# Decoder layer on 8 cores: the first head group projected in whole float32 instead of from split pairs

## The chip, the cores and the metric

The program runs on the 8 cores of one Trainium2 chip. Each core computes 2 of the 16 sequences, with all weights, and no core talks to another. A time is that of the slowest core in device microseconds. The engines of a core are TensorE (PE, with its weight loads PEld), VectorE (DVE), ScalarE (ACT), GpSimd (POOL) and SyncE (SP), which issues all transfers.

## The reference, cut to what matters

One decoder layer over x of 16 x 128 x 256 in float32: attention with 16 heads of 128 and rotary positions, a second mixing stage with a context, and a feed-forward part of 8 experts, each followed by a layer norm. The change touches the projections of the first four heads.

```python
q = jnp.einsum('btm,hmd->bthd', x, w_aq)      # m = 256, 16 heads, d = 128
k = jnp.einsum('btm,hmd->bthd', x, w_ak)
v = jnp.einsum('btm,hmd->bthd', x, w_av)
q, k = _rope(q), _rope(k)
s = jnp.einsum('bihd,bjhd->bhij', q, k) / D_HEAD
p = jax.nn.softmax(s - INF_APPROX * mask, axis=-1)
r = jnp.einsum('bhid,hdm->bim', jnp.einsum('bhij,bjhd->bhid', p, v), w_ao)
x = _layernorm(x + r)
```

## The kernel before

Every engine has its program written out as a list of calls, in the order in which it runs them; they meet in semaphores. The 16 heads go in four groups of four (`HEADS_AT_ONCE`). x comes transposed, 256 features as two blocks of 128 partitions, 2 sequences of 128 tokens as 256 columns.

**Split pairs.** A float32 operand w is split as hi = w rounded to the type float32r, and lo = w - hi. A product is then hi x hi + lo x hi + hi x lo, three products of float32r. `set_hi(name)` waits for the transfer `raw_in[name]` and makes hi, `set_lo(name)` subtracts; both run on the engine in whose list they stand. raw and lo share their place in memory. Names are a kind, a head group and for group 0 a piece: `q0a` is head 0, `q0b` head 1, `q0c` heads 2 and 3 of q; `v0` is v of all four heads.

**The path of a head.** `project_qk(n)` on TensorE makes q and k of head n for both sequences in one of two PSUM banks, and from n = 2 on waits for `scale(n - 2)`. `swap(n)` on ScalarE copies it with its halves exchanged (two copies) to `swp`, `scale(n)` on VectorE multiplies by the cosines (in `consts`) into `rot`, `times_sin(n)` on GpSimd multiplies `swp` by the sines, and `rotate(n)` on VectorE adds. `project_v(hg, b)` makes v of a group for a sequence, `copy_v` takes it out. When four heads are rotated, `scores(0)` follows. `make_kv(step)` on GpSimd, in the list behind `times_sin(3)`, makes a part of the products of the second stage out of `ctxT`, and waits for both `ctxT` and `x_tok`. `wake()` runs 11 products of zeros on TensorE before anything has landed.

**Transfers.** All stand in SyncE's list: xT, v0, q0a, k0a, q0b, q0c, k0b, k0c, consts, q1, k1, ctxT, v1, the first piece of toe, x_tok. After these, `k2` and `q2` wait for `qk_projected` to be 4, since they take the buffers of group 0. The weights of q and k lie in memory as partition, block, then the columns of all four heads, so a piece of one head is two runs of 512 bytes in each partition.

Of the kernel before, what the change touches and what calls it, by code (L numbers as in the profile page):

```python
# [71 lines left out]
SPLIT_NAMES = ["q0a", "q0b", "q0c", "k0a", "k0b", "k0c", "v0", "o0"]  # L72
# [39 lines left out]
def program(nc, xT_d, x_d, ctxT_d, w_q, w_k, w_v, w_o, toe_d, gu_d, down_d, consts_d, out):  # L112
# [6 lines left out]
    xT_hi, xT_lo, xT_raw = keep.split("xT", [P, BLK, LOCAL, SEQ])  # L119
# [74 lines left out]
    raw_in, hi_set, lo_set = ({n: semaphore(f"{s}_{n}") for n in SPLIT_NAMES} for s in ("raw_in", "hi_set", "lo_set"))  # L194
# [48 lines left out]
    with block:  # L243
        @block.sync
        def _(sp):
            def load(name):
# [74 lines left out]
        def _(pe):  # L321
# [12 lines left out]
            def project_qk(n):  # L334
# [560 lines left out]
        def _(dve):  # L895
# [188 lines left out]
            set_hi("v0")  # L1084
            set_hi("q0a")
            set_lo("q0a")
            set_lo("k0a")
            set_lo("q0b")
            set_hi("k0b")
            set_lo("k0b")  # L1090
            set_hi("k0c")
            set_lo("k0c")
# [127 lines left out]
        def _(pool):  # L1220
# [154 lines left out]
```

## Time and profile before

| | |
|---|---|
| median of 3 runs | 143.79 us (143.78 to 145.02) |
| span of the profiled execution, slowest core (core 5) | 141.8 us |
| span of the other cores | 138.9 to 140.9 us |
| VectorE busy | 118.9 us, 84% of the span |
| TensorE busy | 112.2 us, 79% |
| GpSimd busy | 82.1 us, 58% |
| chain of waits | VectorE 55%, TensorE 22%, transfers 5% |
| read from memory | 15.09 MB |

The profiled execution's own time is not listed apart; the median of the runs is 2.0 us above its span. Times in the views count from the span's start.

### The profile page before, as it was taken

The numbers are of one execution on the slowest core, as the hardware profiler recorded it, in microseconds if no ns is written. First come the engines' busy times: TensorE is split into PE (matmuls) and PEld (weight loads), VectorE is DVE, ScalarE is ACT, GpSimd is POOL, SyncE is SP. The second block draws the span as 40 slices with busy tenths as digits, with TensorE's granted clock in tenths as the row PEclk, the third lists the DMA queues.
The fourth block names the chain that finished last, engine by engine and source line by source line (L and its number), as shares of the span: only waits on it lengthen the run. The fifth ranks groups of instructions, "written<-read, shape, count | busy, mean of one in ns | idle before, by whom it ended". The sixth has DMA issues, their size and how long they took to land.

```text
span 141.8 us, 2264 instructions; the slowest of 8 cores (138.9 to 141.8 us)
## 1 busy us (share of the span) xinstructions
PE 112.2 (79%) x748; PEld 102.3 (72%) x748; DVE 118.9 (84%) x248; ACT 75.4 (53%) x180; POOL 82.1 (58%) x85
## 2 busy tenths in 40 slices
PE   7727999996983999889576896998197869699970
PEld 7617998795864999779555785997095748688960
DVE  0179499999999999999999999669997799847572
ACT  3104689684979199595680798654041342234600
POOL 0055347969999999999799094559401870100011
PEclk9999999999997799999999999999959999999997
DMA  3989933999999100607932000000000000000002
GB/s 86 198 186 333 341 154 44 348 354 275 250 314 383 47 0 0 185 0 200 393 95 94 0 0 0 7 0 0 0 5 0 0 2 0 0 0 0 5 0 74
DMA packets 9179, 15.50 MB, mean 109 GB/s; under 512 B 592, under 2 KB 5840, under 8 KB 9168
## 3 DMA queue, kind: packets, MB, share of 16 engines
q1 hardware_dynamic: 9168, 15.36, 35.1%
q8 instruction: 6, 0.10, 0.3%
q14 instruction: 5, 0.04, 0.1%
HBM read 15.09 MB, written 0.26 MB: 108 GB/s over the span
## 4 chain that ended last, share of the span: by engine, by line
DVE 55%; PE 22%; issue 10%; DMA 5%; ACT 3%; POOL 2%; POOLq 0%; SPq 0%; DVEq 0%; ACTq 0%
DVE rot L923 7%; DVE toe L952 6%; DMA wv_raw<-in_w_v 5%; DVE u L1019 5%; DVE z L999 5%; DVE rot L915 4%; DVE prob L933 4%; DVE oT_lo L943 3%; DVE gu_hi L899 3%; DVE wq_lo L904 2%; PE bank L352 2%; PE bank L502 2%; PE bank L356 2%; DVE wk_lo L904 2%; PE bank L349 2%
## 5 line engine op out<-in xcount | busy, mean ns | idle before, releaser
L1231 POOL TENSOR_TENSOR swp<-swp,consts 128x512 f32<-128x512 f32 x16 | 24.0, 1510 | 6.2 <-ACT swp L705 6.2
L923 DVE TENSOR_TENSOR rot<-rot,swp 128x512 f32<-128x512 f32 x16 | 18.1, 1147 | 0.1
L1246 POOL TENSOR_TENSOR kv<-ctxT 128x128 f32<-128x128 f32 (+7 forms) x32 | 16.2, 539 | 0.0
L1236 POOL TENSOR_TENSOR prob<-prob,rinv 128x512 f32<-128x512 f32 x8 | 10.0, 1254 | 9.5 <-DVE rinv L939 9.5
L704 ACT COPY swp<-bank 64x512 f32<-64x512 f32 x16 | 9.3, 584 | 9.3 <-DVE rot L923 5.5
L718 ACT ACTIVATE prob<-prob,nmax 128x128 f32<-128x128 f32 x32 | 12.5, 396 | 3.3 <-DVE nmax L933 3.3
L404 PE MATMUL bank<-probT,v 128*128 128x128 f32 x64 | 9.6, 298 | 3.9 <-DVE oT_lo L943 3.2
L380 PE MATMUL bank<-rot 128*128 128x128 f32 x64 | 8.9, 281 | 4.7 <-DVE rot L923 2.6
L915 DVE TENSOR_TENSOR rot<-bank,consts 128x512 f32<-128x512 f32 x16 | 10.8, 678 | 2.1 <-ACT swp L705 2.1
L1254 POOL TENSOR_TENSOR rstd_x<-var_x,half_neg 128x1 f32<-128x1 f32 x4 | 2.2, 552 | 17.5 <-DVE var_x L972 17.5
L380 PEld LDWEIGHTS bank<-rot 128*128 128x128 f32 x64 | 7.8, 191 | 6.1 <-DVE rot L923 3.2
L404 PEld LDWEIGHTS bank<-probT,v 128*128 128x128 f32 x64 | 8.5, 208 | 4.3 <-issue 3.4
L349 PE MATMUL bank<-xT_hi,wq_hi 128*128 128x256 f32 x32 | 8.0, 336 | 3.6 <-DVE wq_hi L899 2.9
L734 ACT CAST oT_hi<-bank 128x512 fp32r<-128x512 f32 x8 | 4.7, 588 | 11.1 <-PE bank L404 11.1
L952 DVE SCALAR_TENSOR_TENSOR toe<-consts,toe 128x128 f32<-128x128 f32 x16 | 10.3, 693 | 0.0
L422 PE MATMUL bank<-wo_both,oT_hi 128*128 128x256 f32 x64 | 10.3, 307 | 0.0
L442 PE MATMUL bank<-kv,toe 128*128 128x144 f32 x32 | 8.1, 339 | 2.5 <-issue 2.5
L502 PE MATMUL bank<-gu_hi,x2T_hi 128*128 128x512 f32 (+2 forms) x22 | 8.0, 370 | 1.9 <-DVE h L1065 1.4
L349 PEld LDWEIGHTS bank<-xT_hi,wq_hi 128*128 128x128 f32 x32 | 5.8, 214 | 5.1 <-DVE wq_hi L899 3.2
L1224 POOL TENSOR_TENSOR wv_lo<-wv_raw,wv_hi 128x1024 fp32r<-128x1024 f32 x2 | 4.8, 2376 | 8.0 <-DVE wv_hi L899 8.0
L705 ACT COPY swp<-bank 64x512 f32<-64x512 f32 x16 | 9.3, 579 | 0.2
L1254 POOL TENSOR_TENSOR rstd_out<-var_out,half_neg 128x1 f32<-128x1 f32 x2 | 1.2, 598 | 13.7 <-DVE var_out L972 13.7
(129 smaller groups left out, 363.5 us busy)
## 6 DMA issues: line engine op xcount, KB each, us to landing
wv_raw<-in_w_v SPq DMA_DIRECT2D x4, 512.0 KB, 7.9
wo_raw<-in_w_o SPq DMA_DIRECT2D x4, 512.0 KB, 8.4
gu_raw<-in_gu SPq DMA_DIRECT2D x4, 512.0 KB, 9.3
wq_raw<-in_w_q SPq DMA_DIRECT2D x3, 512.0 KB, 6.7
wk_raw<-in_w_k SPq DMA_DIRECT2D x3, 512.0 KB, 5.4
toe<-in_toe SPq DMA_DIRECT2D x2, 640.0 KB, 5.7
toe<-in_toe SPq DMA_DIRECT2D x2, 384.0 KB, 9.3
down_raw<-in_down SPq DMA_DIRECT2D x1, 640.0 KB, 5.8
```

Source lines behind the costliest of these rows:

```text
L349: nc.tensor.matmul(to, hi[:, k], x_hi[:, k], start=k == 0, stop=False)
L380: mm = nc.tensor.matmul(to, rotated_of(i, "q", j), rotated_of(i, "k", j), start=True, stop=True)
L404: mm = nc.tensor.matmul(ps_o[:, at], v[hg % RING][b][:, at], probT[i % 2][:, at], start=True, stop=True)
L422: nc.tensor.matmul(ps_r[b], oT[i % 2][0][:, j * P:(j + 1) * P], both[:, j, a], start=first and j + a == 0, stop=False)
L502: nc.tensor.matmul(to, x2T[b][0][:, k], gu_hi[:, k, cols], start=k == 0, stop=False)
L718: e = nc.scalar.activation(prob[i % 2][:, j], prob[i % 2][:, j], ACT.Exp, bias=nmax[i % 2][:, j:j + 1], scale=-1.0, accum_out=rsum[i % 2][ ...
L915: nc.vector.tensor_tensor(to, view(ps_qk[n % 2], 2 * LOCAL, SEQ), cos.unsqueeze(1).to_broadcast([P, 2 * LOCAL, SEQ]), ALU.mult).then_inc(s ...
L923: nc.vector.tensor_tensor(to, to, swp[n % 2], ALU.add).then_inc(rotated, 1)
L952: nc.vector.scalar_tensor_tensor(out=diagonal, in0=ident, scalar=skip[:, g:g + 1], in1=diagonal, op0=ALU.mult, op1=ALU.add).then_inc(toe_s ...
L1231: nc.gpsimd.tensor_tensor(s, s, sin.unsqueeze(1).to_broadcast([P, 2 * LOCAL, SEQ]), ALU.mult).then_inc(sin_set, 1)
L1236: nc.gpsimd.tensor_tensor(p, p, r, ALU.mult).then_inc(normed, 1)
L1246: m = nc.gpsimd.tensor_tensor(to[:, :, :, j:j + n], src[:, :, :, i:], src[:, :, :, i:i + 1].to_broadcast([P, KV_GROUPS, BLK * LOCAL, n]), ...
```

## The change

Group 0 is no longer split. TensorE multiplies the raw float32 weights with the raw float32 x, one product in place of three, for q, k and v of the first four heads. It waits for the transfers themselves (`raw_in`) instead of `hi_set` and `lo_set`. The calls `set_hi` and `set_lo` for q0a to q0c, k0a to k0c and v0 leave the lists of VectorE, ScalarE and GpSimd. x is still split for the later groups, and `xT_raw` gets a place of its own, as it must outlive `xT_lo`. The wait for `xT_lo` moves to head 4. The q and k weights of all groups are laid out as partition, head, block, columns, so that a piece of one head is one run of 1 KB in each partition, and `q0c` one of 2 KB. SyncE issues q0a, k0a, q0b, k0b and consts ahead of v0. On ScalarE `copy_v(0, 0)` goes ahead of `set_hi("q1")`, on VectorE `rotate(1)` ahead of `set_lo("q1")`.

```diff
@@ x and the weights in memory
-    xT_hi, xT_lo, xT_raw = keep.split("xT", [P, BLK, LOCAL, SEQ])
+    xT_hi, xT_lo = (keep(f"xT_{n}", [P, BLK, LOCAL, SEQ], F32R) for n in ("hi", "lo"))
+    xT_raw = keep("xT_raw", [P, BLK, LOCAL, SEQ])
...
-        for n in "qkv":
-            part[n, i] = keep.split(f"w{n}{i}", [P, BLK, WIDE])
+        for n in "qk":
+            part[n, i] = keep.split(f"w{n}{i}", [P, HEADS_AT_ONCE, BLK, HEAD_DIM])
+        part["v", i] = keep.split(f"wv{i}", [P, BLK, WIDE])
@@ SyncE
             sp.dma_start(xT_raw, xT_d).then_inc(xT_in, 16)
-            load("v0")
             load("q0a")
             load("k0a")
             load("q0b")
+            load("k0b")
+            sp.dma_start(consts, consts_d).then_inc(consts_in, 16)
+            load("v0")
             load("q0c")
-            load("k0b")
             load("k0c")
-            sp.dma_start(consts, consts_d).then_inc(consts_in, 16)
             load("q1")
@@ TensorE, project_qk
+                    if hg == 0:
+                        pe.wait_ge(raw_in[name + "abcc"[j]], 16)
+                        if n == 0:
+                            pe.wait_ge(xT_in, 16)
+                        for k in range(BLK):
+                            mm = nc.tensor.matmul(to, whole[:, k], x[:, k], start=k == 0, stop=k == BLK - 1)
+                        continue
                     pe.wait_ge(hi_set[name], 1)
@@ TensorE, project_v
-                pe.wait_ge(lo_set[f"v{hg}"], 1)
+                pe.wait_ge(lo_set[f"v{hg}"], 1) if hg else pe.wait_ge(raw_in["v0"], 16)
...
+                    else:
+                        mm = nc.tensor.matmul(ps_v, xT_raw[:, k, b], whole[:, k], start=k == 0, stop=k == BLK - 1)
@@ ScalarE
             set_xT_hi()
-            set_hi("k0a")
-            set_hi("q0b")
-            set_hi("q0c")
             swap(0)
             swap(1)
+            copy_v(0, 0)
             set_hi("q1")
-            copy_v(0, 0)
@@ GpSimd
-            set_lo("v0")
-            set_lo("q0c")
             times_sin(0)
@@ the weights' layout
+    def by_head(w):
+
+        w = w.reshape(HEAD_GROUPS, HEADS_AT_ONCE, BLK, P, HEAD_DIM)
+        return w.transpose(0, 3, 1, 2, 4)
```

How TensorE's list begins shows in the next two pieces. Before, from the wake products to the second half of head 0 (bank2), with wq0_hi and wq0_lo the pair of q:

```order
L332 MATMUL bank7<-zeros_86 128x128 x11
L349 MATMUL bank2<-xT_hi_51,wq0_hi_56 128x256 x2
L352 MATMUL bank2<-xT_hi_51,wq0_lo_57 128x256 x2
L356 MATMUL bank2<-xT_lo_52,wq0_hi_56 128x256 x2
L349 MATMUL bank2<-xT_hi_51,wk0_hi_59 128x256 x2
L352 MATMUL bank2<-xT_hi_51,wk0_lo_60 128x256 x2
L356 MATMUL bank2<-xT_lo_52,wk0_hi_59 128x256 x2
```

After, from the same place to the first batch of v (bank4), with the semaphores waited for:

```order
L342 MATMUL bank7<-zeros_86 128x128 x10
L360 MATMUL bank2<-xT_raw_53,wq0_raw_58 128x256 [waits xT_in,raw_in_q0a]
L360 MATMUL bank2<-xT_raw_53,wq0_raw_58 128x256
L360 MATMUL bank2<-xT_raw_53,wk0_raw_61 128x256 [waits xT_in,raw_in_k0a]
L360 MATMUL bank2<-xT_raw_53,wk0_raw_61 128x256
L360 MATMUL bank3<-xT_raw_53,wq0_raw_58 128x256 [waits raw_in_q0b]
L360 MATMUL bank3<-xT_raw_53,wq0_raw_58 128x256
L360 MATMUL bank3<-xT_raw_53,wk0_raw_61 128x256 [waits raw_in_k0b]
L360 MATMUL bank3<-xT_raw_53,wk0_raw_61 128x256
L386 MATMUL bank4<-wv0_raw_64,xT_raw_53 128x512 [waits raw_in_v0]
```

Three products of a pair have become one of whole float32, and the waits are for transfers.

VectorE's list before, from behind the lower part of x to the first `rotate` (L899 is `set_hi`, L904 `set_lo`, L915 `scale`, L923 `rotate`):

```order
L899 CAST wv0_hi_62<-wv0_raw_64 128x1024
L899 CAST wq0_hi_56<-wq0_raw_58 128x2x128
L904 TENSOR_TENSOR wq0_lo_57<-wq0_raw_58,wq0_hi_56 128x2x128
L904 TENSOR_TENSOR wk0_lo_60<-wk0_raw_61,wk0_hi_59 128x2x128
L904 TENSOR_TENSOR wq0_lo_57<-wq0_raw_58,wq0_hi_56 128x2x128
L899 CAST wk0_hi_59<-wk0_raw_61 128x2x128
L904 TENSOR_TENSOR wk0_lo_60<-wk0_raw_61,wk0_hi_59 128x2x128
L899 CAST wk0_hi_59<-wk0_raw_61 128x2x256
L904 TENSOR_TENSOR wk0_lo_60<-wk0_raw_61,wk0_hi_59 128x2x256
L915 TENSOR_TENSOR rot_87<-bank2,consts_49 128x512
L915 TENSOR_TENSOR rot_87<-bank3,consts_49 128x512
L923 TENSOR_TENSOR rot_87<-rot_87,swp0_90 128x512
```

And after, from the same place (L917 is `set_lo`, L928 `scale`, L936 `rotate`):

```order
L928 TENSOR_TENSOR rot_87<-bank2,consts_49 128x512
L928 TENSOR_TENSOR rot_87<-bank3,consts_49 128x512
L936 TENSOR_TENSOR rot_87<-rot_87,swp0_90 128x512
L936 TENSOR_TENSOR rot_87<-rot_87,swp1_91 128x512
L917 TENSOR_TENSOR wq1_lo_66<-wq1_raw_67,wq1_hi_65 128x1024
L928 TENSOR_TENSOR rot_87<-bank2,consts_49 128x512
L917 TENSOR_TENSOR wk1_lo_69<-wk1_raw_70,wk1_hi_68 128x1024
```

The nine splits of group 0 are gone, and `rotate(1)` stands ahead of the lower part of q1.

## Rows read from the trace of the kernel before

**Rows 1.** The page, VectorE's busy tenths in 40 slices of the span

```profile
DVE  0179499999999999999999999669997799847572
```

**Rows 2.** Span and granted clock of cores 0, 3 and 5

```profile
core 0: 139.9 us, clock 0.932
...
core 3: 139.2 us, clock 0.948
...
core 5: 141.8 us, clock 0.970
```

**Rows 3.** Timeline of GpSimd on core 5; columns: start us, us, engine, line

```profile
23.37 1.46 POOL L1231 TENSOR_TENSOR swp<-swp,consts 128x512 f32<-128x512 f32 x1 [0.77 <-ACT swp L705]
24.79 3.21 POOL L1246 TENSOR_TENSOR kv<-ctxT 128x128 f32<-128x128 f32 x8
```

**Rows 4.** Timeline of GpSimd on cores 0 and 3, `make_kv(0)`

```profile
22.79 3.21 POOL L1246 TENSOR_TENSOR kv<-ctxT 128x128 f32<-128x128 f32 x8
...
21.75 3.22 POOL L1246 TENSOR_TENSOR kv<-ctxT 128x128 f32<-128x128 f32 x8
```

**Rows 5.** Timeline of VectorE on core 5

```profile
8.04 0.69 DVE L899 CAST wv_hi<-wv_raw 128x1024 fp32r<-128x1024 f32 x1 [2.23 <-DMA wv_raw<-in_w_v]
...
8.97 2.47 DVE L904 TENSOR_TENSOR wq_lo<-wq_raw,wq_hi 128x256 fp32r<-128x256 f32 x1
...
29.35 1.68 DVE L923 TENSOR_TENSOR rot<-rot,swp 128x512 f32<-128x512 f32 x1
```

**Rows 6.** Timeline of ScalarE on core 5

```profile
4.46 0.62 ACT L696 CAST xT_hi<-xT_raw 128x512 fp32r<-128x512 f32 x1 [2.45 <-DMA xT_raw<-in_xT]
10.66 0.41 ACT L692 CAST wk_hi<-wk_raw 128x256 fp32r<-128x256 f32 x1 [5.57 <-DMA wk_raw<-in_w_k]
...
22.71 0.58 ACT L705 COPY swp<-bank 64x512 f32<-64x512 f32 x1
23.32 1.05 ACT L692 CAST wv_hi<-wv_raw 128x1024 fp32r<-128x1024 f32 x1
```

**Rows 7.** Timeline of TensorE on core 5

```profile
1.05 5.06 PE L332 MATMUL bank<-zeros 128*128 128x128 f32 x22 [1.05 <-DVE zeros L1076]
...
18.22 0.39 PE L349 MATMUL bank<-xT_hi,wq_hi 128*128 128x256 f32 x2
...
19.64 0.40 PE L349 MATMUL bank<-xT_hi,wq_hi 128*128 128x256 f32 x2
...
35.19 1.10 PE L404 MATMUL bank<-probT,v 128*128 128x128 f32 x8
36.05 0.48 PE L324 MATMUL bank<-wv_hi,xT_hi 128*128 128x512 f32 x1
```

**Rows 8.** Core 0 by stretches; last three columns: granted clock, DMA share, GB/s

```profile
5.00:9.00 4.00, 0.62 (x6) 0.42 (x4) 3.27 (x3) 0.41 (x1) 2.34 (x1) 0.92 0.72 163
9.00:12.00 3.00, 2.95 (x13) 2.95 (x14) 2.35 (x5) 1.02 (x2) 1.03 (x1) 0.50 1.04 364
12.00:18.00 6.00, 6.00 (x35) 5.64 (x34) 4.33 (x7) 4.05 (x7) 2.90 (x3) 0.73 0.97 277
```

**Rows 9.** SyncE's issues on core 5, of q1, k1 and x_tok

```profile
6.47 0.43 SPq L267 DMA_DIRECT2D wq_raw<-in_w_q  x1
6.94 0.92 SPq L267 DMA_DIRECT2D wk_raw<-in_w_k  x1
...
10.19 0.67 SPq L294 DMA_DIRECT2D x_tok<-in_x  x1
```

**Rows 10.** The same three: count, KB each, us from issue to landing

```profile
wq_raw<-in_w_q SPq DMA_DIRECT2D x1, 512.0 KB, 9.0
...
wk_raw<-in_w_k SPq DMA_DIRECT2D x1, 512.0 KB, 9.8
...
x_tok<-in_x SPq DMA_DIRECT2D x1, 256.0 KB, 10.6
```

**Rows 11.** Timeline of TensorE on core 0, its first product

```profile
9.05 0.80 PE L349 MATMUL bank<-xT_hi,wq_hi 128*128 128x256 f32 x2 [3.44 <-DVE wq_hi L899]
```

More of the change, by code:

```diff
@@ L68 @@
 DOWN_PIECES = [slice(0, 4), slice(4, EXPERTS + 1)]
-SPLIT_NAMES = ["q0a", "q0b", "q0c", "k0a", "k0b", "k0c", "v0", "o0"]
+WHOLE_NAMES = ["q0a", "q0b", "q0c", "k0a", "k0b", "k0c", "v0"]
+SPLIT_NAMES = ["o0"]
 SPLIT_NAMES += [t + str(hg) for hg in range(1, HEAD_GROUPS) for t in "qkvo"]
@@ L193, in program @@
     toe_in = [semaphore(f"toe_in{i}") for i in range(len(TOE_LOADS))]
[L194 removed]
+    raw_in = {n: semaphore(f"raw_in_{n}") for n in WHOLE_NAMES + SPLIT_NAMES}
+    hi_set, lo_set = ({n: semaphore(f"{s}_{n}") for n in SPLIT_NAMES} for s in ("hi_set", "lo_set"))
     zeros_set, xT_hi_set, xT_lo_set, const_set = (semaphore(n) for n in ("zeros_set", "xT_hi_set", "xT_lo_set", "const_set"))
@@ L217, in view, with heads_of @@
         return t.rearrange(f"p ({' '.join(names)}) -> p {' '.join(names)}", **dict(zip(names, shape)))
+    def heads_of(i):
+        return {"a": slice(0, 1), "b": slice(1, 2), "c": slice(2, HEADS_AT_ONCE)}.get(i[-1], slice(0, HEADS_AT_ONCE))
     def weights(name):
         kind, i = name[0], name[1:]
-        if kind in "qkv":
-            cols = {"a": slice(0, P), "b": slice(P, 2 * P), "c": slice(2 * P, WIDE)}.get(i[-1], slice(0, WIDE))
-            return [w[:, :, cols] for w in part[kind, int(i[0]) % W_BUFS]]
+        if kind == "v":
+            return part[kind, int(i) % W_BUFS]
+        if kind in "qk":
+            return [w[:, heads_of(i)] for w in part[kind, int(i[0]) % W_BUFS]]
         if kind == "o":
@@ L247, in load @@
                 kind, i = name[0], name[1:]
-                if kind in "qkv":
-                    cols = {"a": slice(0, P), "b": slice(P, 2 * P), "c": slice(2 * P, WIDE)}.get(i[-1], slice(0, WIDE))
-                    src = {"q": w_q, "k": w_k, "v": w_v}[kind][int(i[0])][:, :, cols]
+                if kind == "v":
+                    src = w_v[int(i)]
+                elif kind in "qk":
+                    src = {"q": w_q, "k": w_k}[kind][int(i[0])][:, heads_of(i)]
                 elif kind == "o":
@@ L339, in project_qk @@
                     pe.wait_ge(scaled, n - 1)
-                x_hi, x_lo = (w.rearrange("p k b t -> p k (b t)") for w in (xT_hi, xT_lo))
+                x_hi, x_lo, x = (w.rearrange("p k b t -> p k (b t)") for w in (xT_hi, xT_lo, xT_raw))
                 for a, t in enumerate("qk"):
-                    name = f"{t}{hg}" + ("" if hg else "abcc"[j])
+                    name = f"{t}{hg}"
                     to = ps_qk[n % 2][:, a * LOCAL * SEQ:(a + 1) * LOCAL * SEQ]
-                    hi, lo = (w[:, :, j * P:(j + 1) * P] for w in part[t, hg % W_BUFS][:2])
+                    hi, lo, whole = (w[:, j] for w in part[t, hg % W_BUFS])
+                    if hg == 0:
[5 more added lines that the diff above has]
+                        continue
                     pe.wait_ge(hi_set[name], 1)
-                    if n == 0:
-                        pe.wait_ge(xT_hi_set, 1)
+                    if n == HEADS_AT_ONCE:
+                        pe.wait_ge(xT_lo_set, 1)
                     for k in range(BLK):
@@ L1083, in _ @@
             set_xT_lo()
[L1084 to L1092, printed above, removed]
             scale(0)
@@ L1095, in _ @@
             rotate(0)
+            rotate(1)
             set_lo("q1")
-            rotate(1)
             scale(2)
```

11 lines of the change are left out of this document (4 added, 7 removed).

## The prediction

> **What bounds the kernel now.** First the busy time in slices: VectorE is busy for 84% of the span, more than any other, and each slice of 3.5 us from 18 us to 88 us is at nine tenths or more [rows 1]. Of the chain of waits it holds 55%. So taking work off an engine helps only where it lets that long run begin earlier. The next view is the table of cores beside their timelines [rows 2, 3, 4], because the eight cores run the same program and differ only in how fast their first transfers and TensorE's clock were. The reader is to compare two numbers of each core: when GpSimd starts its first `make_kv`, and the span. On core 5 it starts at 24.79 and the span is 141.8, a difference of 117.0 us; on core 0 it is 139.9 - 22.79 = 117.1, on core 3 139.2 - 21.75 = 117.5. Over all eight cores, of which three are shown, the difference lies between 117.0 and 117.6. What core 5 lost in the first 25 us it never won back, and what core 3 was ahead it never lost. **The span is that start plus 117 us**, at least for starts from 21.75 to 24.79.
>
> The reason that this instruction is the marker stands in the same rows: `make_kv(0)` starts when `times_sin(3)` ends (23.37 + 1.46), runs 3.2 us, and `times_sin(4)` follows; VectorE's `rotate(4)`, which needs its product, starts at 29.35 [rows 3, 5], 4.56 us after `make_kv(0)` started.
>
> The third view is the front itself on core 5. xT lands at 4.46, v0 at 8.04, k0a at 10.66 [rows 5, 6]. TensorE wakes with zero products until 6.1 [rows 7]. The lower part of q0a is a subtraction that takes 2.47 us on VectorE, as GpSimd works beside it on v0 [rows 5], and TensorE waits for it until 11.5. Then it runs at the lower level of its clock. Core 0 shows the clock: granted 0.92 on average between 5 and 9, 0.50 (1.2 GHz) between 9 and 12, 0.73 over 12 to 18 [rows 8]. 0.92 of 4 us means that the low level began 0.64 us before 9, near 8.4, and 0.73 of 6 us that it lasted to 15.2.
>
> **The change, part by part.** The sum is made for core 5, the slowest, against its span of 141.8 us. The median of the runs is 143.79, so 2.0 us lie outside the span; I add them at the end.
>
> *The split of head group 0 goes.* VectorE loses nine instructions (order of VectorE), ScalarE three, GpSimd two. They all stand before `scale(0)`, so nothing else is hidden under them. They are worth what the chain from landing to `qk_projected` loses, which is worked out below. `set_xT_lo` stays, and has until the fifth head to be ready: nothing. `set_lo("q1")` now stands behind `rotate(1)`; `rotate(1)` is ready long before q1: nothing.
>
> *The products get dearer.* A head was twelve float32r products: 19.64 - 18.22 = 1.42 us at the high level. Four whole products of 128 columns take 36.05 - 35.19 = 0.86 us [rows 7], so 0.215 for 128 columns and 0.43 for 256. A head is now four of them at 256 columns, 1.72 us; a batch of v is two at 512, also 1.72 where it was 1.40. Six such blocks cost 6 x 0.3 = +1.8 us at the high level. At the low level each takes 3.4 us.
>
> *The transfers change places.* How many KB are ahead of a load decides when it lands. On core 5: 256 KB by 4.46, 768 by 8.04, 1024 by 10.66, 2572 (q1) by 6.47 + 9.0 = 15.5, k1 by 6.94 + 9.8 = 16.7, x_tok by 10.19 + 10.6 = 20.8 [rows 5, 6, 9, 10]. q1 and all behind it keep their place. On the same curve, k0a (now 512 KB) lands at 6.3, k0b (768) at 8.0, consts (1036) at 10.7, v0 (1548) at 12.3, q0c and k0c (2060) by 13.9.
>
> *The chain.* TensorE: head 0 from 6.3 to 8.0, head 1 to 9.7; then it waits for v0, now 512 KB behind its old place: batch 0 of v 12.3 to 14.0; head 2 (k0c is there at 13.9) to 15.7; head 3 to 17.4; v of batch 1 to 19.1. ScalarE: a cast of 1024 columns takes 1.05 and a pair of `swap` copies 1.18 [rows 6]. `set_hi("q1")` 15.5 to 16.55, `swap(2)` to 17.75, `set_hi("k1")` to 18.8, `swap(3)` to 20.0. GpSimd: `times_sin(3)` takes 1.5, so `make_kv(0)` can start at 21.5. x_tok, for which it waits too, is there at 20.8. So the **start moves from 24.79 to 21.5, 3.3 us**. The dearer products are hidden: head 3 is done 1.4 us before ScalarE comes to it, because ScalarE is held by the landings of q1 and k1. If that cover went, up to 1.8 us would come back. What is late next is x_tok, only 0.7 us behind. On core 0, with earlier landings, x_tok near 20.6 sets the start, 2.2 us before its 22.79, span 137.7. So core 5, or one like it, stays the slowest.
>
> 21.5 + 117.0 = 138.5 span, + 2.0 = **140.5 us**.
>
> *The layout.* q0a, k0a, q0b and k0b were two runs of 512 bytes in each partition and are now one of 1 KB; q0c and k0c one of 2 KB. Nothing prices that alone. Between 5 and 9 us, as those pieces moved, core 0 took 163 GB/s, and 364 between 9 and 12 [rows 8]. Bounds: if the runs are the whole cause, the 0.6 MB of that stretch would take 1.8 us instead of 4, 2.2 us saved; at the other end they move at the rate that v0, in 4 KB runs, had on core 5 (512 KB in 8.04 - 4.46 = 3.6 us, 146 GB/s), and 0.4 us is lost. I take 0, since that row shows long runs as slow as the short ones behind them.
> The Trainium skill (DMA: Bandwidth & Descriptors, Specifications) puts the least transfer for full rate at 512 bytes. By that rule the old runs were long enough and the layout gives nothing, so the time stays 140.5; by the rate of the rows at its best end it would be near 139. What no run here shows yet is the same pieces in both layouts.
>
> **The rivals.** *The clock falls in the wait for v0.* Between head 1 and v0 TensorE would idle from 9.7 to 12.3, 2.6 us. On core 0 it sat idle for 3.44 us before 9.05, so since 5.6, when the clock fell near 8.4, 2.8 us later [rows 8, 11]. That is too close to exclude. It then stayed low for 6.1 us after work came back at 9.05. Here: v of batch 0 until 15.7, head 2 until 18.8 (2.7 us at the low level, the rest at the high), head 3 20.5, `swap(3)` 21.7, `times_sin(3)` 23.2: 23.2 + 117.0 + 2.0 = 142.2. With a low stretch of 3.5 us it is 141.4. Against it: TensorE goes from its wake products straight into head 0, and the wait may be shorter.
>
> *The transfers come sooner.* If the longer runs lift the rate, q1, k1 and x_tok land about 1.5 us earlier, and the start goes to 20.0: 139.0. For it speaks the 163 against 364 GB/s, against it v0's own rate.
>
> *The gain is given back.* Starts below 21.75 are outside what the eight cores show. If something later, a toe or an o load or GpSimd's queue, lies at a fixed time, the start of core 3 is the best that counts, and if it lies a little before core 5's, all is lost: 143.8. Against it: core 3 ran 3 us before core 5 to the end, and the loads of group 2 are released by `qk_projected`, so they move with the work.
>
> *Slower.* TensorE stays at the low level through all of group 0: 6.3 + 5 x 3.4 = 23.3 for head 3, 26.7 for v, and head 4 at 28.2; `swap(4)` 29.4, `times_sin(4)` 30.9, and `rotate(4)` starts at 30.9, not 29.35: 141.8 + 1.6 + 2.0 = 145.4. It decides once head 3 ends later than 24.8 - 1.5 - 1.2 = 22.1. For it: the clock was low on core 0 for 6.8 us, and whole float32 gives it dearer work [rows 8]. Against: core 5's heads went by in 1.42 us from 18.2 on, after 7 us of steady products [rows 7].
>
> **How the numbers follow.** The forecast as worked out 0.43; the clock falls 0.28; transfers sooner 0.13; given back 0.09; slower 0.07. The likeliest gives 140.5. The range 139.0 to 142.7 takes in the sooner transfers and the fallen clock, and leaves out the last two. A measurement of this kernel tells about 1% (1.4 us) from no change. Faster by more than that, below 142.35: 0.43 + 0.13 + nearly all of the clock's case, 0.25, gives 0.81; slower 0.06; the same 0.13.
>
> **What would show it.** Right: `make_kv(0)` of the slowest core near 21.5, its span 117 us later; head 0 directly behind the wake products; ScalarE's `swap(3)` behind `set_hi("k1")`, not behind TensorE; head 0 at 1.7 us. Wrong if `make_kv(0)` starts early and the difference grows beyond 117.6 (given back), if the granted clock is 0.5 around 12 us, or if v0 lands much off 12.3. The weakest steps are the landing curve, since it differs by over 2 us among the cores, and the clock.

## The result, and the profile after

The changed kernel takes 142.55 us (median of 20 runs, 141.29 to 145.16) beside 143.73 of the kernel before (20 runs). The ratio is 0.990, 95% interval 0.987 to 0.993: faster by 1.0%, where 2.3% was forecast. Some executions of every kernel come out slow, with cores of a die at a lower granted clock: medians here are of all executions, ratios and their intervals of the others alone. The profiled execution took 141.70 us with a span of 139.8 on core 5, so 1.9 us lie outside.

The page of the changed kernel, VectorE's slices, against [rows 1], and the spans and mean granted clock of cores 0 and 5, against [rows 2]:

```profile
DVE  0101589999999999999999997769996799847572
```

```profile
core 0: 139.7 us, clock 0.955
...
core 5: 139.8 us, clock 0.951
```

The long run of nines begins one slice later than before, at 21 us in place of 17.7, and is 18 slices long in place of 20, as VectorE's busy time fell from 118.9 to 111.7 us. So the slices do not show whether the front got earlier; GpSimd's start does. The other six spans are 136.9 to 139.1.

GpSimd on core 5, then on cores 0 and 1, `make_kv(0)`, against [rows 3, 4]:

```profile
21.38 1.30 POOL L1235 TENSOR_TENSOR swp<-swp,consts 128x512 f32<-128x512 f32 x1 [0.99 <-ACT swp L721]
22.64 3.21 POOL L1250 TENSOR_TENSOR kv<-ctxT 128x128 f32<-128x128 f32 x8
...
22.20 3.21 POOL L1250 TENSOR_TENSOR kv<-ctxT 128x128 f32<-128x128 f32 x8
...
22.37 1.68 POOL L1250 TENSOR_TENSOR kv<-ctxT 128x128 f32<-128x128 f32 x5 [2.36 <-DMA x_tok<-in_x]
```

The rule of the marker held: 139.8 - 22.64 = 117.2 on core 5, 139.7 - 22.20 = 117.5 on core 0. Nothing is given back later. But the start moved by 2.15 us on core 5, where 3.3 was forecast, and by 0.6 on core 0, where 2.2 was.

TensorE on core 5 from its wake products on, against [rows 7]:

```profile
1.05 5.06 PE L342 MATMUL bank<-zeros 128*128 128x128 f32 x22 [1.05 <-DVE zeros L1089]
5.91 1.41 PE L360 MATMUL bank<-xT_raw,wq_raw 128*128 128x256 f32 x4
9.79 1.82 PE L360 MATMUL bank<-xT_raw,wk_raw 128*128 128x256 f32 x4 [2.47 <-DMA wk_raw<-in_w_k]
11.40 1.91 PE L360 MATMUL bank<-xT_raw,wq_raw 128*128 128x256 f32 x4
...
17.61 1.03 PE L360 MATMUL bank<-xT_raw,wq_raw 128*128 128x256 f32 x4
...
19.34 2.12 PE L386 MATMUL bank<-wv_raw,xT_raw 128*128 128x512 f32 x4
```

```profile
9.00:12.00 3.00, 2.21 (x6) 1.81 (x7) 0.00 (x0) 0.35 (x1) 0.00 (x0) 0.68 1.00 389
```

Head 0 begins right behind the zeros. Then TensorE waits for k0a until 9.79, and works at the lower level (the last row is core 5 from 9 to 12 us; its last three columns are granted clock, 0.68, DMA share and GB/s): from 9.79 to 11.40 the four products of k take 1.61, nearly twice the 0.86 of later ones. A head at the high level is 19.34 - 17.61 = 1.73 us (1.72 forecast).

ScalarE on core 5, then its cast of q1 on core 0, against [rows 6]:

```profile
3.41 0.62 ACT L712 CAST xT_hi<-xT_raw 128x512 fp32r<-128x512 f32 x1 [1.39 <-DMA xT_raw<-in_xT]
...
16.09 0.59 ACT L728 COPY v<-bank 128x512 f32<-128x512 f32 x1 [0.54 <-PE bank L386]
16.79 1.05 ACT L708 CAST wq_hi<-wq_raw 128x1024 fp32r<-128x1024 f32 x1
17.86 0.58 ACT L720 COPY swp<-bank 64x512 f32<-64x512 f32 x1
...
19.06 1.05 ACT L708 CAST wk_hi<-wk_raw 128x1024 fp32r<-128x1024 f32 x1
20.13 0.58 ACT L720 COPY swp<-bank 64x512 f32<-64x512 f32 x1
...
16.37 1.04 ACT L708 CAST wq_hi<-wq_raw 128x1024 fp32r<-128x1024 f32 x1 [2.11 <-DMA wq_raw<-in_w_q]
```

From `set_hi("q1")` on these rows follow the forecast chain step for step, 1.3 us late from its first link on. SyncE's issue of q1 on core 5 (start, length), and the loads with count, KB each and us from issue to landing, against [rows 9, 10]:

```profile
5.84 0.59 SPq L277 DMA_DIRECT2D wq_raw<-in_w_q  x1
```

```profile
wq_raw<-in_w_q SPq DMA_DIRECT2D x1, 512.0 KB, 10.9
...
x_tok<-in_x SPq DMA_DIRECT2D x1, 256.0 KB, 12.9
```

q1 landed at 5.84 + 10.9 = 16.7, not 15.5. On core 5 ScalarE was itself busy with `copy_v(0, 0)` until 16.68, behind the late k0a and the low clock, so there either delay alone gives this start. On core 0 ScalarE sat idle for 2.11 us until q1 came.

What slowed the transfers shows first in core 0's stretches. First a stretch of the kernel before that was not shown, the one ahead of [rows 8]; then the changed kernel:

```profile
2.00:5.00 3.00, 3.00 (x16) 3.00 (x15) 0.00 (x0) 0.63 (x2) 0.00 (x0) 1.00 0.85 261
```

```profile
2.00:5.00 3.00, 3.00 (x16) 3.00 (x15) 0.29 (x1) 0.64 (x2) 0.00 (x0) 1.00 0.82 111
5.00:9.00 4.00, 2.60 (x12) 1.83 (x11) 0.40 (x1) 0.00 (x0) 0.00 (x0) 1.00 0.83 177
9.00:12.00 3.00, 2.86 (x13) 2.17 (x12) 0.69 (x1) 1.62 (x3) 0.86 (x1) 1.00 1.06 379
```

The DMA engines are as busy from 2 to 5 us (0.82 to 0.85) and move 111 GB/s, not 261. That is 0.45 MB behind after 3 us, worth 1.2 us at 379 GB/s. But the bytes alone do not explain q1. On core 0 it landed at 16.4 where it had been 6.21 + 7.5 = 13.7 before, 2.7 us later. And core 5, from the start to 12 us, before and then after:

```profile
0.00:12.00 12.00, 6.36 (x26) 5.78 (x27) 4.78 (x7) 3.03 (x5) 2.65 (x6) 1.00 0.73 175
```

```profile
0.00:12.00 12.00, 8.47 (x32) 7.54 (x33) 0.86 (x2) 2.26 (x3) 0.30 (x5) 0.92 0.69 212
```

By 12 us core 5 had 2.5 MB in place of 2.1, and q1 still came 1.2 us later. Over the eight cores it landed at 13.2 to 15.5 before and at 13.8 to 16.7 now. That the front is slow is shown; how its loss is passed on to q1 is not.

### The profile page after: what moved, and what is told of

Same layout as the page of the kernel before. It is cut to its first block, busy times and chain, and to the rows that moved or that the text cites. A ratio compares the mean times of both kernels' runs of the same rounds, so it can differ in the third digit from the quotient of the medians.

```text
span 139.8 us, 2210 instructions; the slowest of 8 cores (136.9 to 139.8 us)
## 1 busy us (share of the span) xinstructions
PE 112.9 (81%) x728; PEld 101.3 (72%) x728; DVE 111.7 (80%) x239; ACT 74.2 (53%) x177; POOL 78.0 (56%) x83
## 3 DMA queue, kind: packets, MB, share of 16 engines
q1 hardware_dynamic: 8400, 15.36, 36.0%
## 4 chain that ended last, share of the span: by engine, by line
DVE 48%; PE 32%; issue 7%; DMA 6%; POOL 2%; ACT 2%; SPq 1%; POOLq 0%; DVEq 0%; ACTq 0%
DVE rot L936 8%; DMA wk_raw<-in_w_k 6%; PE bank L360 6%; DVE toe L965 6%; DVE u L1032 5%; DVE z L1012 5%; PE bank L396 4%; DVE prob L946 3%; DVE rot L928 3%; PE bank L386 3%; DVE gu_hi L912 2%; PE bank L518 2%; DVE oT_lo L956 2%; PE bank L420 2%; PE bank L519 2%
## 5 line engine op out<-in xcount | busy, mean ns | idle before, releaser
L1235 POOL TENSOR_TENSOR swp<-swp,consts 128x512 f32<-128x512 f32 x16 | 23.5, 1480 | 17.3 <-ACT swp L721 17.3
L928 DVE TENSOR_TENSOR rot<-bank,consts 128x512 f32<-128x512 f32 x16 | 10.8, 679 | 10.1 <-ACT swp L721 10.1
L936 DVE TENSOR_TENSOR rot<-rot,swp 128x512 f32<-128x512 f32 x16 | 17.9, 1140 | 0.1
L965 DVE SCALAR_TENSOR_TENSOR toe<-consts,toe 128x128 f32<-128x128 f32 x16 | 12.2, 812 | 0.0
L438 PE MATMUL bank<-wo_both,oT_hi 128*128 128x256 f32 x64 | 9.5, 290 | 0.0
L458 PE MATMUL bank<-kv,toe 128*128 128x144 f32 x32 | 7.3, 311 | 2.5 <-issue 2.5
L1258 POOL TENSOR_TENSOR rstd_out<-var_out,half_neg 128x1 f32<-128x1 f32 x2 | 1.2, 598 | 13.7 <-DVE var_out L985 13.7
L946 DVE CUSTOM_DVE_ANT_0 prob<-bank,consts 128x128 f32<-128x128 f32 x32 | 7.3, 283 | 1.7 <-PE bank L408 1.0
L438 PEld LDWEIGHTS bank<-wo_both,oT_hi 128*128 128x128 f32 x64 | 8.1, 189 | 0.0
L800 ACT ACTIVATE gate<-bank,probs 128x128 f32<-128x128 f32 x16 | 4.9, 371 | 6.0 <-PE bank L522 3.5
## 6 DMA issues: line engine op xcount, KB each, us to landing
toe<-in_toe SPq DMA_DIRECT2D x2, 384.0 KB, 10.9
```

What stands on the lines that cost most here:

```text
L438: nc.tensor.matmul(ps_r[b], oT[i % 2][0][:, j * P:(j + 1) * P], both[:, j, a], start=first and j + a == 0, stop=False)
L928: nc.vector.tensor_tensor(to, view(ps_qk[n % 2], 2 * LOCAL, SEQ), cos.unsqueeze(1).to_broadcast([P, 2 * LOCAL, SEQ]), ALU.mult).then_inc(s ...
L936: nc.vector.tensor_tensor(to, to, swp[n % 2], ALU.add).then_inc(rotated, 1)
L946: m = nc.vector.tensor_tensor_reduce(prob[i % 2][:, j], ps_s[:, j * P:(j + 1) * P], mask, -1.0 / HEAD_DIM, 3e38, ALU.add, ALU.min, nmax[i ...
L965: nc.vector.scalar_tensor_tensor(out=diagonal, in0=ident, scalar=skip[:, g:g + 1], in1=diagonal, op0=ALU.mult, op1=ALU.add).then_inc(toe_s ...
L1235: nc.gpsimd.tensor_tensor(s, s, sin.unsqueeze(1).to_broadcast([P, 2 * LOCAL, SEQ]), ALU.mult).then_inc(sin_set, 1)
```

## The experiments

Ratios are to the kernel before on the same chip. "Difference" is the span less the start of `make_kv(0)`, 117 us in both kernels.

**The old order of the transfers.** v0 goes ahead of q0a again, and consts behind k0c.

```diff
+            load("v0")
             load("q0a")
             load("k0a")
             load("q0b")
+            load("q0c")
             load("k0b")
-            sp.dma_start(consts, consts_d).then_inc(consts_in, 16)
-            load("v0")
-            load("q0c")
             load("k0c")
+            sp.dma_start(consts, consts_d).then_inc(consts_in, 16)
```

> The changed kernel with the old order of transfers: v0 ahead of the pieces of q0 and k0, consts behind them. All else as changed. Theory P (packets): from about 3.5 to 6.5 us a core finishes few packets whatever their size, so 4 KB packets of v0 carry four times what 1 KB pieces carry; with v0 back in that stretch some 1.4 MB are in by 9 us, as before the change (1.0 MB in the changed kernel on core 0), q1 lands at 14 to 15.5, x_tok near 20.6, make_kv(0) starts at 20.6 to 21.7, and the kernel is 0.5 to 1% faster than the changed one, ratio to before about 0.980 to 0.985. Theory B (only bytes count, as the prediction had it): q1 and x_tok land where they do in the changed kernel, head 0 starts 2 us later, and the ratio is 0.99 to 1.00.

Measured: 145.03 us, ratio 1.005 (1.000 to 1.009). Its first product and the stretches of core 5:

```profile
8.62 2.07 PE L360 MATMUL bank<-xT_raw,wq_raw 128*128 128x256 f32 x4 [3.08 <-DMA wq_raw<-in_w_q]
```

```profile
2.00:5.00 3.00, 3.00 (x17) 3.00 (x16) 0.69 (x1) 0.63 (x2) 0.00 (x0) 1.00 0.97 207
5.00:9.00 4.00, 0.92 (x6) 0.73 (x6) 0.00 (x0) 0.00 (x0) 0.00 (x0) 0.90 0.63 118
9.00:12.00 3.00, 2.94 (x7) 1.86 (x7) 0.00 (x0) 0.00 (x0) 0.00 (x0) 0.50 1.04 398
```

The ratio fits neither expectation. v0 moves fast, and the slow stretch goes to where the small pieces now are. q1 landed at 13.5 to 15.6 us over the cores, as early as before the change. TensorE idles 3 us for q0a and works at the lower level, 0.50. Without splits, but with the pieces still behind v0, nothing is gained.

**The old layout.** The weights lie as partition, block, columns of four heads again, in the new order of transfers.

```diff
-        "w_q": by_head(a["L0_attn_w_aq"]), "w_k": by_head(a["L0_attn_w_ak"]),
+        "w_q": by_group(a["L0_attn_w_aq"]), "w_k": by_group(a["L0_attn_w_ak"]),
```

> The changed kernel with the old layout of q and k: a piece of one head is two runs of 512 bytes in each partition again, not one of 1 KB. Order and whole float32 as changed. Theory P: twice the packets for the same bytes in the stretch where packets are slow, so k0b lands 1 us or more later and the kernel is 0.5 to 1% slower than the changed one, ratio to before 0.995 to 1.00. Theory S (stride: all cores read the same quarter of the addresses, as each piece is a quarter of every row): no difference, since it is the same quarter, ratio 0.99. Theory B: no difference either.

Measured: 142.86 us, ratio 0.993 (0.990 to 0.996), the same as the changed kernel. On core 5 k0a, and on core 7 x_tok:

```profile
7.53 1.13 PE L359 MATMUL bank<-xT_raw,wk_raw 128*128 128x256 f32 x4 [1.33 <-DMA wk_raw<-in_w_k]
...
25.52 1.63 POOL L1249 TENSOR_TENSOR kv<-ctxT 128x128 f32<-128x128 f32 x5 [3.19 <-DMA x_tok<-in_x]
```

k0a came 2.3 us sooner than in the changed kernel, though in runs of 512 bytes. But q1 landed later than there, at 16.1 to 18.7 us over the cores, and x_tok was late, waited for on four cores. So twice the run length does not move the first pieces faster, and what it does for the loads behind them leaves no clear difference in time. Both layouts have pieces with gaps between their runs.

**Pieces without gaps.** The q and k weights of group 0 are stored once more, each piece by itself; in the core's memory nothing changes, and the runs stay 1 and 2 KB.

```diff
+        "first": np.stack([w[:, h:h + 1] for h in (0, 1) for w in (q, k)]),
+        "second": np.stack([w[:, 2:] for w in (q, k)]),
...
+                    if name in ("q0a", "k0a", "q0b", "k0b"):
+                        src = first_d[("q0a", "k0a", "q0b", "k0b").index(name)]
+                    elif name in ("q0c", "k0c"):
+                        src = second_d[("q0c", "k0c").index(name)]
```

> The changed kernel, but each piece of q0 and k0 lies in memory as one block without gaps (128 KB, the two-head pieces 256 KB); packets stay 1 KB and 2 KB long, order and bytes are the same. Theory S (stride): the gaps are the cause of the slow start, k0a lands by 6 us instead of 6.7 to 9.8, and the kernel is 1% or more faster than the changed one, ratio to before near 0.98. Theory P (packets): nothing changes, 1 KB packets remain as slow, ratio 0.99.

Measured: 144.04 us, ratio 0.998 (0.994 to 1.003). TensorE on core 5, two stretches of core 0, and core 5's `make_kv(0)`, span and two stretches:

```profile
5.52 1.03 PE L364 MATMUL bank<-xT_raw,wq_raw 128*128 128x256 f32 x4
6.39 1.03 PE L364 MATMUL bank<-xT_raw,wk_raw 128*128 128x256 f32 x4
...
10.60 2.39 PE L390 MATMUL bank<-wv_raw,xT_raw 128*128 128x512 f32 x4 [1.46 <-DMA wv_raw<-in_w_v]
```

```profile
2.00:5.00 3.00, 3.00 (x20) 3.00 (x19) 0.42 (x1) 0.64 (x2) 0.00 (x0) 1.00 0.86 215
5.00:9.00 4.00, 3.63 (x18) 2.87 (x16) 0.27 (x1) 1.49 (x3) 0.00 (x0) 1.00 0.91 242
```

```profile
19.88 3.22 POOL L1254 TENSOR_TENSOR kv<-ctxT 128x128 f32<-128x128 f32 x8
...
core 5: 140.0 us, clock 0.822
...
12.00:18.00 6.00, 6.00 (x20) 4.22 (x19) 3.35 (x5) 4.33 (x7) 1.27 (x1) 0.81 0.97 305
...
34.00:90.00 56.00, 50.40 (x335) 47.16 (x334) 52.07 (x108) 38.19 (x99) 46.13 (x45) 0.81 0.34 110
```

The transfers now run at 215 and 242 GB/s, k0a is there by 6.39 (the forecast's 6.3), q1 lands at 12.8 to 14.4, and `make_kv(0)` starts at 19.88 on core 5, at 19.3 to 21.8 over the eight. **The gaps, not the length of the runs, had slowed the first pieces.** The Trainium skill (DMA: Bandwidth & Descriptors, Specifications) asks for at least 512 bytes in a transfer for full rate; all three layouts meet that, and the rows differ by a factor of two.

But the difference is 140.0 - 19.88 = 120.1: 3 us of gain were lost behind the marker. The granted clock was 0.81 from 12 us to the end, on core 0 after a fall below that (0.58 from 12 to 15).

**q0 and k0 whole.** Each is one transfer of 512 KB in runs of 4 KB, ahead of consts and v0.

```diff
-            load("q0a")
-            load("k0a")
-            load("q0b")
-            load("k0b")
+            load("q0")
+            load("k0")
```

> The changed kernel with q0 and k0 each in one transfer of 512 KB (4 KB runs): xT, q0, k0, consts, v0, q1 and so on. TensorE's first head waits for all of k0. Theory P (packets): in the stretch where packets are slow 4 KB packets bring the bytes of before, k0 lands at 7 to 9 us, no later than the piece k0a does now, and q1 to x_tok land 1 to 2 us earlier; make_kv(0) near 20.5 on all cores, ratio to before 0.975 to 0.985, so faster than the changed kernel. Theory S says the same here, since whole rows have no gaps. Theory B: k0 needs 1280 KB and lands at 9.5 to 11.5, head 0 is 1 to 2 us later, ratio 0.99 to 1.00.

Measured: 142.81 us over six runs that spread from 140.36 to 145.90, ratio 0.983 (0.976 to 0.990), from three of them. In the profiled one (143.32 us) cores 0 and 1 had the granted clock 0.81 to the end (spans 141.5 and 139.5, difference 120.4 to 120.6), the others lay at 136.7 to 139.6 with 117. The same two cases stand side by side in one execution.

**Split pairs with the new transfers.** The kernel before with the changed layout and order; the splits of v0, q0c and k0c stand behind `scale(1)`, `swap(1)` and `times_sin(1)`, since their data come later.

```diff
             set_lo("k0b")
-            set_hi("k0c")
-            set_lo("k0c")
             scale(0)
             scale(1)
+            set_hi("v0")
+            set_hi("k0c")
+            set_lo("k0c")
```

> The changed kernel with one part taken out: the first group is projected in split pairs again, as in the kernel before, while the layout of the weights by head and the new order of the transfers stay. Theory A (the gain was lost to the late first transfers, whole float32 itself takes some 3 us of split steps off the path): the first pieces land as in the changed kernel (swap of the first head at 8.5 to 10 us), ScalarE then does its set_hi steps on q1 and k1 behind more VectorE and GpSimd work, make_kv starts 0.5 to 2 us later than in the changed kernel, 143.3 to 144.5 us, a ratio to the kernel before of 0.995 to 1.005. Theory B (whole float32 costs as much in TensorE time and clock as it saves): make_kv starts no later than in the changed kernel, ratio 0.98 to 0.99. On the clock: if the whole float32 products are what brings the granted 0.81 after 18 us, this kernel shows 1.00 there; if the order of transfers does, 0.81 is still there.

Measured: 149.33 us, ratio 1.040 (1.036 to 1.043); `make_kv(0)` at 26.1 to 31.6. Both expectations missed. **The same with pieces without gaps:**

> As the run before it, with the pieces of the first q and k weights contiguous in memory too. The compact pieces gave the kernel with whole float32 an early start of make_kv (19.3 to 21.8 us) and a granted clock of 0.81 from 12 us to the end, which cost some 3 us behind it. Theory A (the whole float32 products bring the low clock): the granted clock is 1.00 behind 12 us, make_kv starts at 20 to 21.5 us, the stretch behind it is the 114 us of before, 140 to 141 us, a ratio of 0.975 to 0.985. Theory B (any early dense start on all cores at once brings it): 0.81 again to the end, stretch behind it 117 us, 143.5 to 144.5 us, a ratio of about 1.00.

Measured: 145.03 us, ratio 1.014 (1.011 to 1.017), `make_kv(0)` at 24.2 to 25.7, difference 117: later than either expectation had it. TensorE's wait for v on core 5:

```profile
15.82 0.80 PE L334 MATMUL bank<-wv_hi,xT_hi 128*128 128x512 f32 x1 [5.69 <-POOL wv_lo L1234]
```

With split pairs a late v0 has still to be split on VectorE and GpSimd, TensorE idles 5.7 us and its granted clock then is 0.50 from 15 to 18. So in these programs it is whole float32 that lets the new order pay. These two do not isolate its cost, since they add that wait. Split pairs that began as early, at 5.4 to 5.8 us, did not bring 0.81 to the end, but all eight cores also ran at the lower level from 15 to 18 us, so this does not single out whole float32 either.

**The kernel before with pieces without gaps.** Split pairs, old order.

> The kernel before (split pairs, old order of the transfers) with one thing changed: the weights of the first q and k group lie head by head in pieces contiguous in memory. If gaps between the pieces are what slows the first transfers in both kernels, the first products start at 5 to 6 us instead of 6 to 7.5, the transfers behind them are 0.5 to 1.5 us earlier, make_kv starts at 20.5 to 22 us, 141 to 142.5 us, a ratio of 0.98 to 0.99. If the transfers of before were limited by bytes and not by gaps, nothing moves: ratio 0.997 to 1.003. A granted clock of 0.81 to the end here would say that neither whole float32 nor the new order is needed for it.

Measured: 143.39 us, ratio 1.000 (0.998 to 1.002). On core 5 the first landings were some 1.5 us earlier and the lower part of q0a was ready by 9.96, but TensorE then ran at a granted 0.50 to 0.54 until 15 us; `make_kv(0)` at 21.1 to 23.7. Better pieces alone are worth nothing here.

**One wake product.** Pieces without gaps, and one product of zeros in place of eleven.

```diff
-WAKE_PRODUCTS = 11
+WAKE_PRODUCTS = 1
```

> The changed kernel with contiguous pieces of the first q and k weights, as in the run that showed 0.81 to the end, and with one wake product instead of eleven ahead of the first real product. Theory A (the low clock is the answer to how much TensorE does on all cores by about 12 us): with less work ahead the first products run at the lower level for a while, 1 to 2 us later, and the granted clock behind 12 us is 1.00, make_kv at 20.5 to 22.5 us, stretch behind it 114 us, 140.5 to 142 us, ratio 0.98 to 0.99. Theory B (it is a state of the chip that the early simultaneous start as such brings): 0.81 to the end as before, ratio 0.995 to 1.005.

Measured: **139.95 us, ratio 0.977 (0.974 to 0.980)**. TensorE, the stretches of core 5 and its span:

```profile
1.06 0.79 PE L346 MATMUL bank<-zeros 128*128 128x128 f32 x2 [1.06 <-DVE zeros L1093]
3.86 2.08 PE L364 MATMUL bank<-xT_raw,wq_raw 128*128 128x256 f32 x4 [2.00 <-DMA wq_raw<-in_first]
5.72 1.91 PE L364 MATMUL bank<-xT_raw,wk_raw 128*128 128x256 f32 x4
```

```profile
12.00:18.00 6.00, 6.00 (x23) 4.18 (x22) 4.06 (x5) 3.61 (x5) 1.77 (x2) 1.00 0.93 333
18.00:34.00 16.00, 15.18 (x99) 13.84 (x98) 15.68 (x29) 12.40 (x26) 13.69 (x15) 0.82 0.91 260
34.00:90.00 56.00, 47.59 (x341) 44.60 (x340) 52.05 (x112) 39.14 (x101) 46.77 (x46) 0.94 0.39 118
```

```profile
core 5: 137.8 us, clock 0.936
```

The ratio is better than either expectation had it. The real products start at 3.86 in the time of the lower level (1.86 us from q to k), and `make_kv(0)` at 20.75; difference 117.0. The column of the granted clock says 1.00 there, so this slow beginning shows only in the products' own times.

Four variants followed, to see what that result hangs on. **One wake product in the changed kernel:**

> The changed kernel with one wake product instead of eleven, nothing else. With contiguous pieces this step gave 139.95 us, with the granted clock 0.81 only from 18 to 34 us. Theory A (what is left to gain in the changed kernel is the late landing of its pieces): head 0 runs at the lower level while its pieces come late anyway, swap of the first head 0.5 to 2 us later, make_kv 0 to 1.5 us later, ratio 0.985 to 1.00. Theory B (the wake products themselves bring on the lower clock later and cost the changed kernel its gain): make_kv as in the changed kernel or earlier and no 0.81 after 18 us, ratio 0.975 to 0.982.

Measured: 144.18 us over six runs (140.98 to 145.36) beside 145.23 (143.04 to 147.72) of the kernel before, without an interval: undecided. `make_kv(0)` at 21.5 to 22.4, four cores waiting 0.4 to 1.1 us for x_tok. On four cores the difference is 120.0 to 120.4: on core 2 the granted clock was 1.00 until 60 us, 0.88 from 60 to 90 and 0.79 from there to 135. **One wake product, pieces without gaps, split pairs, old order:**

> The kernel before (split pairs, old order of the transfers) with contiguous pieces of the first q and k weights and one wake product instead of eleven. Theory A (the gain of the fastest run came from whole float32 in the new order of transfers, the pieces and the wake products only let it through): make_kv starts at 22.5 to 24 us as with eleven wake products, 143 to 144 us, ratio 0.995 to 1.01. Theory B (contiguous pieces and few wake products alone give it, whatever the first products are): make_kv at 20 to 21 us, 140 to 141 us, ratio 0.975 to 0.985.

Measured: 145.36 us beside the same 145.23, ratio 0.998 (0.994 to 1.002), `make_kv(0)` at 21.1 to 23.8. With split pairs in the old order neither helps, as the first theory had it. Cores 2 and 3 again have a difference of 120.4 and the low clock from 60 us on, with split pairs and one wake product. **Six wake products:**

> The changed kernel with contiguous pieces and six wake products, between the run with eleven (0.81 from 11 us to the end on all cores, 144.0 us) and the one with one (0.81 from 18 to 34 us only, 139.95 us). Theory A (how much TensorE has done when the real products come decides when the low clock begins): either the state of eleven (143.5 to 144.5 us) or that of one (139.5 to 140.5 us), and in the second case with a head 0 up to 1 us earlier; a mixture over cores or runs is the third outcome, 140.5 to 143.5 us, and the cores at 0.81 have a stretch of 117 us behind times_sin(4) beside 114 us of the others. Theory B (the difference of the two was chance of the chip): the clock of the cores has no relation to the number of wake products.

Measured: 143.53 us over six runs, no interval, the mixed outcome: in the profiled one four cores at 0.80 to 0.82, four at 0.94 to 0.98, three of these at 0.50 to 0.59 from 12 to 15 us. **q0 and k0 whole, one wake product:**

> The changed kernel with q0 and k0 as one transfer each (4 KB runs) and one wake product. With eleven, two cores of one die were at 0.81 to the end and set the time, the others had spans of 136.7 to 139.6 us. If one wake product keeps the clock up as with contiguous pieces, no core is at 0.81 behind 34 us, the spans are 137 to 139.5 us, 139.5 to 141.5 us, ratio 0.972 to 0.985; head 0 then starts at 6 to 7.5 us at the lower level, which costs 1 to 1.5 us on cores where ScalarE isn't waiting for q1. If the low clock comes anyway, 142 to 143.5 us, ratio 0.99 to 1.00.

Measured: 144.29 us, ratio 1.001 (0.995 to 1.007), slower than expected either way. The first product starts at 5.6 to 7.7, so late that the lower level of the clock delays `swap(0)`, now at 9.6 to 12.3 (8.6 to 11.2 with eleven).

**Eleven against one on one chip.** The runs with eleven and with one had been on different chips, so three were sent together.

> The changed kernel itself, as the yardstick of the two runs beside it on the same chip. Expected: as it was measured, 142 to 143 us, ratio 0.985 to 0.995, stretch behind times_sin(4) 114 us on undisturbed cores.

> The changed kernel with contiguous pieces of the first q and k weights and the eleven wake products of the original, beside the same with one (the next run) on one chip. Until now the two ran on different chips. Theory A (the number of wake products decides whether the granted clock stays at 0.81 to the end): 0.81 from about 12 us to the end on most cores and a stretch of 117 us here, 143 to 145 us, against 139.5 to 141 us of the next run. Theory B (the chip decided it): both give the same clock and the same time within 1 us.

> As the run before it, with one wake product. Theory A: stretch of 114 us behind times_sin(4), make_kv at 19 to 21 us, 139.5 to 141 us, ratio 0.972 to 0.982. Theory B: the same time as the run before it within 1 us, whichever it is.

Measured: the changed kernel 142.32 us, ratio 0.987 (0.979 to 0.994); pieces without gaps and eleven wake products 144.92, 1.009 (1.004 to 1.014); the same with one **140.21, 0.972 (0.965 to 0.978)**. It was not the chip. Counting each core of each execution on this chip, the mean granted clock was under 0.83 in 82 of 96 with eleven and in 6 of 56 with one; in the changed kernel in 4 of 48. With the earlier runs of the same kernels, on other chips, it is 164 of 192, 6 of 104 and 4 of 208.

The 0.81 is not all that eleven wake products cost with these pieces. The profiled execution with eleven (146.63 us), TensorE on core 0:

```profile
13.38 3.78 PE L390 MATMUL bank<-wv_raw,xT_raw 128*128 128x512 f32 x4 [4.73 <-DMA wv_raw<-in_w_v]
```

Its first heads are done early, it idles 4.73 us for v0, and the granted clock is 0.50 from 12 to 15 us. So it was on cores 0, 2 and 4 (0.50 to 0.64, after waits of 2.05 to 4.73 us): `make_kv(0)` starts there at 21.8 to 24.3, on the other five at 19.3 to 20.1, and cores 0 and 4 have the longest spans, 144.8. With one wake product the first heads run in the time of the lower level, TensorE waits for v0 1.4 us at most in the profiled execution, and no core there fell to 0.50.

The profiled execution with one wake product (142.47 us, above the median) has 0.81 on two cores only. Compare cores 0 and 2, whose `make_kv(0)` starts at 20.02 and 20.01 and `times_sin(4)` at 23.20 and 22.45. Their spans:

```profile
core 0: 140.3 us, clock 0.805
...
core 2: 136.6 us, clock 0.960
```

VectorE near the end, first on core 0, then on core 2: the first part of the feed-forward and its sum.

```profile
118.34 0.55 DVE L1089 TENSOR_TENSOR hT_lo<-bank,hT_hi 128x384 fp32r<-128x384 f32 x1
...
133.70 0.41 DVE L1007 TENSOR_TENSOR o_tok<-bank,x 128x256 f32<-128x256 f32 x1
```

```profile
116.51 0.54 DVE L1089 TENSOR_TENSOR hT_lo<-bank,hT_hi 128x384 fp32r<-128x384 f32 x1
...
130.31 0.41 DVE L1007 TENSOR_TENSOR o_tok<-bank,x 128x256 f32<-128x256 f32 x1
```

Counted from `times_sin(4)`, the stretch is 117.1 us on core 0 and 114.15 on core 2, 2.95 longer. Of this 1.1 is lost by 118 us (only 0.6 by 88 us, while VectorE is the bound) and 1.55 in the feed-forward, 15.36 against 13.80 us, where TensorE is busy for 16.5 of 17 us on core 0.

## Why the prediction was wrong

The mechanism was right and its gain mis-sized: the step that failed is the term for the transfers' places, "q1 and all behind it keep their place".

**The marker** held: 117.2 and 117.5 on cores 5 and 0. The gain was not given back in the changed kernel.

**The price of whole float32** held: 1.73 us for a head. That it is hidden behind ScalarE held on every core: `swap(3)` stands behind the cast of k1.

**The landing curve failed.** The prediction put a load's landing by the KB ahead of it, and by that q1 kept its place. Measured on core 5: k0a by 9.79 in place of 6.3, q1 at 16.7 in place of 15.5, x_tok at 8.89 + 12.9 = 21.8 in place of 20.8. From q1 on the chain ran as worked out: 15.5 to the start at 21.5 is 6.0 us, and the rows give 22.64 - 16.79 = 5.85. So the 1.1 us between 21.5 and 22.64 are this one term, by q1 and, as much, by k0a, whose delay kept ScalarE busy until 16.68. The curve's early points were of xT and v0, which have no gaps; small pieces with gaps don't follow it. The run with pieces without gaps shows the term directly: k0a by 6.39, q1 at 12.8 to 14.4.

**The layout at zero** is not what failed. Its bounds were 2.2 us of gain and 0.4 of loss; with the old runs of 512 bytes in the new order the time was 142.86 us, ratio 0.993 beside 0.990, and q1 landed later still. With the new layout in the old order q1 landed as before the change. So it is small pieces with gaps at the head of the list that delay what follows, in either layout, and to this move the prediction gave no price.

**One core's chain stood for eight.** Core 5's start moved by 2.15 us, but the medians are of the slowest of eight. On core 0 the forecast was 137.7, with x_tok to set the start, and it was 139.7, since q1 came at 16.4; core 1 waited 2.36 us for x_tok. The slowest span of the 20 executions was 140.9 on average, where the profiled one has 139.8: 142.55 against 141.70 us. Outside the span lay 1.7 to 1.9 us, not 2.0.

**The rivals.** In the profiled execution the clock did fall to the lower level, on core 5 alone and around another wait: for k0a, not for v0. Six cores waited 0.55 to 2.28 us for v0 at a granted 1.00. On core 5 q1 landed just as ScalarE came to it, so the low clock did not lengthen the start beyond what q1 gave. In the kernel with better pieces and eleven wake products the rival came true as written, with v0's wait. (Its time for a low stretch of 3.5 us, 141.4, comes out as 140.9 from its own terms.) Transfers sooner: no, q1 and x_tok came later. The slower case did not come. The other low clock that took the gain from the better transfers, 0.81 to the end, was in no rival.

**What was to be had**: with early transfers and one wake product the slowest span is 137.8 and the time 139.95 to 140.21 us, near the forecast's 138.5 and 140.5. The links are not the same there: head 0 starts at 3.86 in the time of the lower level, q1 lands before 15 us, and `make_kv(0)` starts at 20.75, not 21.5. So that the times are close is in part luck.

## What to carry to other kernels

A landing time read from large contiguous loads is no price for small pieces cut out of rows: look at the GB/s of the stretch beside the DMA share, as busy engines with half the bytes were the sign here, and try storing what is needed first by itself. Work out the chain on each core with a wait of its own, since the slowest of eight sets the time. When a front gets earlier, compare the rest of the span too: here the granted clock took back the gain, and work that only kept TensorE awake was what to cut.

## What was not expected of the hardware

Three readings. With the DMA engines busy for 0.82 to 0.86 of the time from 2 to 5 us, core 0 got 111 GB/s with 1 KB runs and gaps of 3 KB, and 215 without gaps. Why the gaps cost that was not tried, nor whether it takes eight cores reading the same rows.

A third granted clock, 0.81, beside 0.50 and 1.00. In the changed kernel on core 0 (0.83 from 18 to 26 us) and in the first run with one wake product (0.82 from 18 to 34) it costs nothing that the marker's difference shows; held to the end it goes with 3 us. No one condition for it is shown. With whole float32, pieces without gaps and eleven wake products it came on most cores from 12 us on; but it also came with whole float32 in the old order (mean under 0.83 in 26 of 112), and late, from 60 us on, with one wake product and with split pairs, where the mean stays above 0.83 and the count misses it. Why one wake product makes it rare with these pieces stays open, as the number of products, and when the first real ones run, were changed together.
And the lower level of TensorE at the start of a kernel, 1.86 us from q to k in the fastest kernel where later ones take 0.86, under a granted clock that the column gives as 1.00.
